# Two chunks of values behind the last transposes in pairs 0 and 3 of the attention phase

**Profiler page.** How to read it: one execution, slowest core, us unless ns; L and a number is a source line. 1 busy time by engine, 2 the same in 40 slices (tenths; PEclk the granted TensorE clock), 3 DMA queues, 4 the chain that set the end, 5 groups by cost and what they waited for, 6 DMA issues and landing times. The chain is left out here.

```text
span 2070.0 us, 46464 instructions
## 1 busy us (share of the span) xinstructions
PE 1998.7 (97%) x12751; PEld 1552.8 (75%) x12751; DVE 1686.3 (81%) x4518; ACT 1574.4 (76%) x3765; POOL 729.0 (35%) x1215
## 2 busy tenths in 40 slices
PE   5999999999999999999999999799999999999998
PEld 4777777777777777777777776588888888888887
DVE  5887777887877877877877877698888899888897
ACT  4888788788878888878788877567777777777775
POOL 2444444444444444444444443022222222222222
PEclk9999999999999999999999999899999999999999
DMA  4000000000000000000000000411112111111111
GB/s 110 22 1 1 0 0 0 0 0 0 0 0 0 0 0 0 0 0 0 0 0 0 0 1 1 123 47 47 46 48 75 55 46 51 46 46 46 46 62 35
DMA packets 41932, 49.46 MB, mean 24 GB/s; under 512 B 3176, under 2 KB 23712, under 8 KB 41888
## 3 DMA queue, kind: packets, MB, share of 16 engines
q1 hardware_dynamic: 41632, 48.41, 7.6%
q0 software_dynamic: 256, 0.53, 0.2%
HBM read 44.47 MB, written 4.46 MB: 24 GB/s over the span
## 5 line engine op out<-in xcount | busy, mean ns | idle before, releaser
L353 POOL TENSOR_SCALAR probs<-probs,rdenom 128x512 f32<-128x512 f32 (+3 forms) x1024 | 529.0, 538 | 693.3 <-DVE rdenom L724 693.3
L590 ACT ACTIVATE probs<-probs,neg_max 128x256 f32<-128x256 f32 (+3 forms) x1024 | 562.9, 552 | 132.4 <-DVE neg_max L715 131.4
L715 DVE CUSTOM_DVE_ANT_0 probs<-banks,mask_w 128x256 f32<-128x256 f32 (+3 forms) x1024 | 434.1, 487 | 102.8 <-PE banks L415 100.7
L1042 ACT ACTIVATE hidden<-banks,b_cols 128x512 f32<-128x512 f32 x512 | 348.4, 685 | 198.9 <-PE banks L908 173.4
L1161 DVE TENSOR_TENSOR hid_lo<-hidden,hid_hi 128x512 fp32r<-128x512 f32 x512 | 386.4, 763 | 68.1 <-ACT hid_hi L1050 55.7
L708 DVE COPY probs_T<-banks 128x512 f32<-128x512 f32 x384 | 260.0, 677 | 111.6 <-PE banks L441 109.2
L441 PE MATMUL banks<-ident,probs 128*128 128x128 f32 x2560 | 340.4, 275 | 2.1 <-DVE z_lo L728 1.5
L980 POOL TENSOR_TENSOR acc<-acc,y_w 128x512 f32<-128x512 f32 x112 | 155.4, 1387 | 489.9 <-DVE y_w L1174 489.9
L441 PEld LDWEIGHTS banks<-ident,probs 128*128 128x128 f32 x2560 | 288.3, 141 | 48.1 <-DVE neg_max L715 19.2
L456 PE MATMUL banks<-probs_T,v_sb 128*64 128x512 f32 (+3 forms) x2048 | 303.9, 439 | 1.6 <-DVE probs_T L708 1.6
L456 PEld LDWEIGHTS banks<-probs_T,v_sb 128*64 128x64 f32 x2048 | 135.6, 136 | 148.4 <-issue 118.9
(11 more groups left out here) (140 smaller groups left out, 3412.7 us busy)
## 6 DMA issues: line engine op xcount, KB each, us to landing
w_rows<-w_kept SPq DMA_DIRECT2D x128, 256.0 KB, 4.1
x_all<-in_L_attn_resid_dram SPq DMA_DIRECT2D x16, 256.0 KB, 2.8
out_dram<-y_result SPq DMA_DIRECT2D x16, 256.0 KB, 2.3
w_raw<-in_L_ffn_W_dram SPq DMA_DIRECT2D x12, 256.0 KB, 5.0
hidden<-in_L_ffn_W_dram SPq DMA_DIRECT2D x4, 256.0 KB, 6.2
v_sb<-in_L_attn_W_Q_dram SPq DMA_DIRECT2D x1, 512.0 KB, 6.1
v_sb<-in_L_attn_W_K_dram SPq DMA_DIRECT2D x1, 512.0 KB, 7.8
v_sb<-in_L_attn_W_V_dram SPq DMA_DIRECT2D x1, 512.0 KB, 11.5
```

Of the source, the lines that this page charges most:

```text
L353: pool.tensor_scalar(part, part, rdenom[:, p % 2, 4 * h + r:4 * h + r + 1], 1.0, ALU.mult, ALU.mult)\
L590: act.activation(part, part, ACT.Exp, bias=neg_max[:, p % 2, col:col + 1], scale=-1.0, accum_out=denom[:, p % 2, col:col + 1]).then_inc(p_ ...
L715: dve.tensor_tensor_reduce(out=probs[:, p % 2, h, at:at + n], in0=S_BANK[u][h][:, col:col + n], in1=mask_w[:, 512 - n:512], scale=-SCALE, ...
L1042: act.activation(hidden[:, e % 2, c, :], banks[:, c, :], ACT.Gelu, bias=b1_cols[:, e * HC + c:e * HC + c + 1]).then_inc(hid, 1)
```

**Timings so far.**

- median of 3 runs: 2071.55 us (2071.41 to 2072.11)
- the profiled execution: its time, its span: 2071.85 us, 2070.0 us
- mean granted TensorE clock: 0.995
- TensorE matmul busy: 1998.7 us, 97%
- VectorE busy: 1686.3 us, 81%
- ScalarE busy: 1574.4 us, 76%
- GpSimd busy: 729.0 us, 35%

**Task.**

```python
x = resid                                             # [16, 512, 128] f32
mod = (silu(c) @ wmod).reshape(16, 6, 1, -1)
sa, ca, ga, sb, cb, gb = (mod[:, i] for i in range(6))   # ga, gb: magnitude at least 0.25
h = layernorm(x) * (1 + ca) + sa
q, k, v = h @ W_Q, h @ W_K, h @ W_V                   # 16 heads of 64
probs = softmax(causal(q @ k.T / sqrt(64)))
x = x + ga * ((probs @ v) @ W_out + b_out)
h = layernorm(x) * (1 + cb) + sb
w = softmax over the top 2 of (h @ Wr + br)           # 8 experts
x = x + gb * sum_e w_e * (gelu(h @ W1[e] + b1[e]) @ W2[e] + b2[e])
```

**Patch.** In each step that has two chunks, the matmuls of the first chunk now follow transposes 4 and stand right ahead of the second chunk's. On ScalarE the evacuation of the first chunk now follows that of transposes 3. These are pairs 0 and 3 of every batch, and pair 1 too in batch 0. No instruction is added or taken away.

```diff
@@ tensor
                             if not begin:
                                 transposes(*prev, 1, young, (b, p))
-                            if len(now) > 1:
-                                values(b, p, 1, now[0])
                             if p == 4 and not first:
                                 attention_T(b - 1, pair(8, b, p) + 8)
...
                                 transposes(*prev, 2, young, (b, p))
                                 transposes(*prev, 3, young, (b, p))
                                 transposes(*prev, 4, young, (b, p))
+                            if len(now) > 1:
+                                values(b, p, 1, now[0])
                             if now:
                                 values(b, p, 0, now[-1])
@@ scalar
                             if not begin:
                                 evac_T(*prev, 1, first and p == 1)
-                            if len(now) > 1:
-                                values_out(b, 1, now[0])
...
                             if not begin:
                                 evac_T(*prev, 3, False)
+                            if len(now) > 1:
+                                values_out(b, 1, now[0])
                             if now:
                                 values_out(b, 0, now[-1])
```

**After the run.** The edit hardly moved the run time (-0.38%).

| | before | after |
|---|---|---|
| median of 6 runs each | 2071.78 us (2071.41 to 2072.52) | 2063.99 us (2063.45 to 2064.29) |
| span of the profiled execution | 2070.0 us | 2062.5 us |
| TensorE matmul busy | 1998.7 us | 1996.8 us |
| VectorE busy | 1686.3 us | 1682.4 us |
| ScalarE busy | 1574.4 us | 1575.2 us |

The changed kernel takes 0.9962 of the time before, 95% interval 0.9949 to 0.9975: 7.8 us less. The granted clock is 0.995 in both.

A forecast was written before the change was run, and what follows sets the result against it. TensorE, 97% busy, was taken to bound the attention phase, so only shortened waits pay. Pair 3's 0.30 us and pair 0's 0.13 us make 0.43 us in 16 batches, 7 us off: 2064.5 us, range 2061 to 2069 us.

The forecast's parts named there:

- Pair 3, through VectorE: Pair 3 into 4: earlier transposes 2 remove VectorE's 0.26 us idle time, so unit 0 waits less; 0.30 us per batch.
- Pair 0: Pair 0 into 1: earlier evacuations of transposes 3 and 4 start the next scores sooner; 0.13 us per batch (0.07 to 0.15).
- Pair 1 of batch 0: Pair 1 of the first batch, which also has the new order, was claimed to add nothing worth counting.
- The way to slower: Transposes 2 might miss a 0.18 us margin behind z_lo; waiting 0.39 us in 32 pairs loses 12.5 us, giving 2077 us.
- The evacuations of both chunks close together: They come closer, but unit 1 of the scores stands over 1 us behind the last values matmul, so they should not show.

**Why the prediction was right.**

Main cause: the kernel is faster since TensorE waits less for two evacuations of transposed probabilities, one on VectorE (ahead of unit 0, the second group of scores of pair 4) and one on ScalarE (ahead of unit 2, the first group of scores of pair 1). With pair 3 alone in the new order it took 2066.6 us (5.0 us less), with pair 0 alone 2070.0 us (1.6 us less), and with the whole change 2063.99 us against 2071.78 us. TensorE's own work stayed what it was.

- **Pair 3, through VectorE, 0.30 us per batch predicted.** The step was that VectorE loses its 0.26 us of idle time ahead of the evacuation of transposes 2, ends that of transposes 4 so much earlier, and is then its own bound. The trace shows this: no idle time, unit 0 0.63 us after unit 2 in place of 0.93, and a start 0.05 us behind the end of the evacuation, before and after. Measured over pairs 3 and 4 the gain is 0.34 us. The prediction took "no more" than the idle time, and its 0.26 to 0.33 us has no working beyond that; the price was a little higher, since VectorE's two operations start 0.61 us apart without the idle time and 0.95 us apart with it, 0.34 us and not 0.26. Pair 3 by itself got 0.04 us shorter, but this is no separate gain: with ScalarE's order alone changed pair 3 got the same 0.04 us and pair 4 lost it again. That VectorE's chain sets this wait is shown by the kernel that only moved the normalization (1.1 us of VectorE's work) behind the evacuation: 8.5 us less with the order of the matmuls untouched.
- **Pair 0, 0.13 us per batch predicted.** It measured 0.14 us, but not by the mechanism given: "earlier evacuations of transposes 3 and 4", made earlier by the matmuls' new place. For this term the number was right by luck: the runs don't bear out its reason. With ScalarE's order changed alone, pair 0 took the same 9.50 us as in the full change (2069.14 us in all, 2.5 us less than before). In pair 0 the evacuation of transposes 3 stood behind that of a chunk of values which nobody wanted so soon, and it is enough to change these two on ScalarE. VectorE's evacuation of transposes 4 has no part in it.
- **Each half of the change.** The prediction didn't price them apart. TensorE's order alone made the kernel 7.6 us slower, 2079.26 us: in pair 0 ScalarE then waits 0.39 us for a chunk that has moved to the end, and holds up transposes 3 behind it, which costs 0.50 us there. The new place of the matmuls serves pairs 3 and 4 alone: 0.08 us by itself, 0.34 us with ScalarE's order beside it, and ScalarE's order alone gives them nothing. ScalarE stood idle in those 0.39 us though transposes 3 were ready: it carried out its operations in program order, so its order has to follow TensorE's here.
- **Pair 1 of batch 0, "adds nothing worth counting".** This step missed by a small sum: with ScalarE's order alone changed the gap there from the last matmul of values to the scores went from 0.87 to 0.40 us, 0.47 us once. With it the sum is 15 times 0.48 us plus 0.47 us, 7.7 us, against 7.8 us measured and 7 us predicted (0.43 us in 16 batches). The forecast total was low by the 0.04 us missing at pair 3 and by this pair.
- **The way to slower, transposes 2 waiting for z_lo.** `z_lo` is VectorE's low part of the weighed values, for which transposes 2 wait. The margin of 0.18 us held: in pair 0 z_lo ends at 660.18, and the 16 transposes from 660.00, of which transposes 2 are the fifth to eighth, have no idle time between them. The time of 2077 us that it would have led to did not come near.
- **The evacuations of both chunks close together.** They don't show: unit 1 of the scores, which wants them, starts 0.71 us after unit 0 in pair 1, and 0.70 us before. Pair 1 takes 9.07 us and 9.05 us before; its unit 0 follows unit 2 by 0.46 us where unit 2 has not waited, and by 0.43 us where it has.

Of TensorE's order the Trainium skill says in "TensorE: Matmul & The Clock Gate", section "Step-by-step: what each phase is for", that matmuls stay in program order and only weight loads are pulled ahead. The traces agree on the order of the matmuls: in the kernel with TensorE's order alone, the evacuation of transposes 4, all that unit 0 of the scores still needed, had ended on VectorE at 670.37, but unit 0 started at 671.89, behind unit 2, which waited for ScalarE until 671.46.

The Trainium skill says in the same section of "TensorE: Matmul & The Clock Gate" that the drain of one matmul overlaps the fill of the next, and that a single isolated matmul can't hide its drain. Behind the wait ahead of unit 0 the second row of matmuls came 0.11 us later than elsewhere (0.34 in place of 0.23 us), which goes that way; behind the wait ahead of unit 2 the matmuls of unit 0 came 0.03 us earlier (0.43 in place of 0.46 us), which does not. No run here shows what part the drain has in either.

**What to carry to other kernels.**

Where an engine that is busy 97% of the time waits, follow the wait to the engine that releases it and look at what stands ahead of the releasing operation there: work nobody waits for yet, such as a chunk of values or a normalization, may stand behind it. Moving only the normalization gave 8.5 us, more than the whole change. Where what one engine puts out is evacuated by another in program order, the two orders have to be moved together: ScalarE's half of this change was worth 2.5 us less, TensorE's half 7.6 us more, and both 7.8 us less. An earlier start on a path that does not end last gives nothing: pair 3's 0.04 us was lost again in pair 4 as long as VectorE held back unit 0. Step lengths, taken over many batches, show gains of 0.1 us that busy shares and even the medians of runs leave unclear.

**What had not been expected of the hardware.**

A wait can cost more than the idle time that the profile shows. On VectorE the bracket of 0.26 us ahead of the evacuation of transposes 2 cost 0.34 us from start to start (0.95 and 0.61 us, means over 11 batches), since without the wait an operation starts 0.08 us ahead of the end that the profile gives for the one before it.

On TensorE, in pair 4 of the kernel before, the first two rows of unit 0 start 0.34 us apart behind the wait, and 0.23 us apart where there is none; the same 0.33 us stand in the changed kernel (693.44 to 693.77), whose row shows no idle time at all. Taking the wait away altogether gave 0.57 us per batch, 0.47 us of start and 0.10 us of this. This is no fixed price of a wait. Where unit 2 has waited, as in pair 1 of the kernel before, unit 0 follows it by 0.43 us, and by 0.46 us where it has not, so there a wait costs a little less than the later start. And the first matmul of values behind the transposes is also followed by the next after 0.32 us, with no wait ahead of it, where later ones stand 0.23 us apart (692.02, 692.25). What the 0.11 us are is open.
